# A graph layer with residual and layernorm on one core: mixes of 512 columns on four batches, and logits summed in PSUM

**Profiler page.** How to read it: one execution, slowest core, us unless ns; L and a number is a source line. 1 busy time by engine, 2 the same in 40 slices (tenths; PEclk the granted TensorE clock), 3 DMA queues, 4 the chain that set the end, 5 groups by cost and what they waited for, 6 DMA issues and landing times.

```text
span 78.2 us, 1887 instructions
## 1 busy us (share of the span) xinstructions
PE 67.7 (87%) x533; PEld 64.1 (82%) x533; DVE 66.0 (84%) x260; ACT 41.5 (53%) x94; POOL 43.3 (55%) x46
## 2 busy tenths in 40 slices
PE   3947999799999999999999999999999999993000
PEld 1307998698999999999999999999999999992000
DVE  1069998764499999999999999999999999999910
ACT  0330607867606193737556473939383735887740
POOL 6300599509699494866758494949395760600000
PEclk9999999999999999999999999999999999999955
DMA  1998106650003104545525282826303030333252
GB/s 19 196 297 242 17 0 193 184 159 8 0 0 102 36 0 137 139 137 135 168 100 172 96 245 71 226 85 191 125 9 134 0 134 16 118 134 134 100 203 99
DMA packets 9574, 8.92 MB, mean 114 GB/s; under 512 B 864, under 2 KB 9440, under 8 KB 9568
## 3 DMA queue, kind: packets, MB, share of 16 engines
q1 hardware_dynamic: 8592, 8.39, 35.1%
q10 hardware_dynamic: 976, 0.46, 2.6%
HBM read 4.65 MB, written 4.19 MB: 113 GB/s over the span
## 4 chain that ended last, share of the span: by engine, by line
PE 78%; DVE 8%; DMA 5%; ACT 2%; issue 2%; ACTq 1%; DVEq 0%
PE ps_o L341 30%; PE ps_o L346 18%; PE ps_h L328 17%; PE ps_x L319 10%; DMA adj_sb<-in_adj_dram 5%; ACT ys L273 2%; DVE count L413 2%; DVE stats L479 1%; DVE at_lo L516 1%; DVE neg_logit L453 1%; DVE neg_max L456 1%; DVE h_lo L462 1%; ACT at_hi L287 1%; PE ps_a L357 1%; DVE ts L471 1%
## 5 line engine op out<-in xcount | busy, mean ns | idle before, releaser
L220 POOL TENSOR_TENSOR zs<-xt,diag_row 128x512 f32<-128x512 f32 x16 | 20.4, 1278 | 17.6 <-PE ps_o L346 14.9
L213 POOL TENSOR_TENSOR xb<-xs,bias_sb 128x512 f32 (+1 forms) x16 | 21.2, 1332 | 0.3 <-DMA bias_sb<-in_L_gnn_bias_dram 0.3
L341 PE MATMUL ps_o<-h_hi,at_hi 128*128 128x256 f32 x64 | 19.3, 302 | 0.2 <-DVE at_lo L516 0.2
L328 PE MATMUL ps_h<-w_sb,xt 128*128 128x128 f32 x128 | 17.8, 285 | 0.4 <-DVE h_lo L462 0.4
L341 PE MATMUL ps_o<-h_hi,at_lo 128*128 128x256 f32 x64 | 18.2, 284 | 0.0
L341 PE MATMUL ps_o<-h_lo,at_hi 128*128 128x256 f32 x64 | 18.1, 283 | 0.0
L328 PEld LDWEIGHTS ps_h<-w_sb,xt 128*128 128x128 f32 x128 | 16.6, 200 | 0.8 <-issue 0.6
L346 PE MATMUL ps_o<-w_diff,zs 128*128 128x128 f32 x128 | 16.9, 275 | 0.0
L273 ACT ACTIVATE ys<-ts,shift,rstd 128x128 f32<-128x128 f32 x38 | 16.1, 482 | 0.0
L264 ACT ACTIVATE std<-mv,eps_col 128x4 f32<-128x4 f32 x16 | 4.8, 297 | 21.2 <-DVE mv L490 21.2
L346 PEld LDWEIGHTS ps_o<-w_diff,zs 128*128 128x128 f32 x128 | 15.7, 192 | 0.0
(11 more groups left out here) (66 smaller groups left out, 47.1 us busy)
## 6 DMA issues: line engine op xcount, KB each, us to landing
xs<-in_x_dram SPq DMA_DIRECT2D x15, 256.0 KB, 2.9
out_dram<-ys SPq DMA_DIRECT2D x15, 256.0 KB, 2.2
xs<-in_x_dram ACTq DMA_DIRECT2D x1, 256.0 KB, 4.3
adj_sb<-in_adj_dram SPq DMA_DIRECT2D x1, 256.0 KB, 3.7
out_dram<-ys SPq DMA_DIRECT2D x2, 128.0 KB, 1.8
w_sb<-in_L_gnn_W_dram ACTq DMA_DIRECT2D x1, 128.0 KB, 6.1
bias_sb<-in_L_gnn_bias_dram ACTq DMA_DIRECT2D x1, 64.0 KB, 6.4
e_col<-in_L_gnn_e_dram ACTq DMA_DIRECT2D x1, 0.5 KB, 4.7
```

The costliest lines, as they stand in the source:

```text
L213: pool.tensor_tensor(xb[:, g, :, :, :].rearrange("p b t f -> p (b t) f"), xs[k][:, :, :, :].rearrange("p b t f -> p (b t) f"), bias_sb[:, ...
L220: pool.tensor_tensor(zs[k % 2][:, :, :, :].rearrange("p b t n -> p b (t n)"), xt[k][:, :, :, :].rearrange("p b t n -> p b (t n)"), diag_ro ...
L328: ins = pe.matmul(ps_h[k % 2][:, t, b, :], xt[k][:, b, t, :], w_sb[:, 1, :], start=True, stop=True)
L341: pe.matmul(ps_o[k % 2][:, t, :, :], a[:, s, t, :], h[k][:, s, :, :], start=(t == 0 and s == 0 and n == 0), stop=False, skip_group_check=True)
```

**Timings so far.**

| what | value |
|---|---|
| time, median of 3 (lowest, highest) | 80.82 us (80.34, 81.26) |
| span of the profiled execution | 78.2 us |
| busy: TensorE, VectorE, ScalarE, GpSimd | 67.7, 66.0, 41.5, 43.3 us |
| busy in 36 to 50 us (14.0 us): TensorE, VectorE, ScalarE, GpSimd | 14.0, 14.0, 8.0, 9.5 us |
| chain that ended last, share of TensorE | 78% |
| ... of mix L341, diagonal L346, products L328, transposes L319 | 30%, 18%, 17%, 10% |
| end of the last matmul | 71.05 us |
| ScalarE's xt copy and h_hi copy, mean of one | 591, 597 ns |
| ScalarE's normalising (128x128), VectorE's (128x128), mean of one | 482, 334 ns |

**Computes.**

```python
# x (32, 256, 128), adj (256, 256), W (2, 128, 128), e (1, 128), bias (128)
h0 = einsum('bnf,fg->bng', x, W[0]);  h1 = einsum('bnf,fg->bng', x, W[1])
m = adj > 0
idx = cumsum(m.reshape(-1).astype(int32)) - 1      # rank of each edge
vals = e[0][idx].reshape(adj.shape)                # beyond the end: the last of e
A = softmax(where(m, vals, -9e15), axis=1)
M = eye(256)
out = einsum('ij,bjg->big', A * M, h0) + einsum('ij,bjg->big', A * (1 - M), h1) + bias
y = layernorm(x + out, eps=1e-5)                   # over the last axis
```

**Modification.** All groups stay in SBUF, each in its own place (no ring, no loop in the code), and all loads of x are issued at once, W first among ScalarE's loads. Four batches (a quad) are mixed together, one t at a time: six matmuls of 512 columns where there were twelve of 256, 16 times in all, with four ps_o buffers; the four transposes of a later group stand one behind each of the first four mix matmuls, while there are groups left. Ten groups of transposes (five before) and four of products (as before) stand ahead of the first mix. The logits are accumulated in one PSUM bank (ps_c): two f32 matmuls of 512 columns (edges absent, and late edges) ahead of the two f32r ones, in place of VectorE's two sums over 512 columns; the maximum and the exponentials read the bank. The diagonal's scaling is done in place, and ScalarE alone normalises, save for two batches of the last half.

```diff
+            def mix(k, g_next):
+                q, t = k // T, k % T
+                pe.wait_ge(h_lo_ok, 2 * q + 2)
+                if k >= 4:
+                    pe.wait_ge(summed, k - 3)
+                n = 0
+                for s in range(T):
+                    for a, h in ((at_hi, h_hi), (at_hi, h_lo), (at_lo, h_hi)):
+                        pe.matmul(ps_o[k % 4][:, :, :], a[:, s, t, :], h[:, q, s, :, :],
+                                  start=(n == 0), stop=False, skip_group_check=True)
+                        if g_next < NG and n < GB * T:
+                            if n == 0:
+                                transpose_wait(g_next)
+                            transpose(g_next, n)
+                        n += 1
+            def mix_diagonal(k):
+                q, t = k // T, k % T
+                pe.wait_ge(z_ready, 2 * q + 2)
+                for b in range(QB):
+                    ins = pe.matmul(ps_o[k % 4][:, b, :], xt[:, 2 * q + b // 2, b % 2, t, :], w_diff[:, :],
+                                    start=False, stop=True, skip_group_check=True)
                 ins.then_inc(mixed, 1)
...
+            pe.wait_ge(ident_ok, 1)
+            transposes(0)
+            transposes(1)
             pe.wait_ge(consts, 6)
             pe.wait_ge(count_ok, 1)
             pe.matmul(ps_a[:, 0:1], before[:, :], count[:, T * N - 1:T * N], start=True, stop=True).then_inc(first_ps_ok, 1)
-            transposes(0, 0, 0)
-            transposes(1, 1, 0)
+            pe.wait_ge(w_in, 16)
+            h_products(0)
+            transposes(2)
...
-            pe.wait_ge(w_in, 16)
-            h_products(0, 0)
-            transposes(2, 2, 0)
-
+            pe.wait_ge(off_edge_ok, 1)
+            pe.matmul(ps_c[:, :], ident_neg[:, :], off_edge[:, :], start=True, stop=False)
+            transposes(3)
+            pe.wait_ge(late_ok, 1)
+            pe.wait_ge(last_ok, 1)
+            pe.matmul(ps_c[:, :], ident_last[:, :], late[:, :], start=False, stop=False)
+            h_products(1)
             pe.wait_ge(owner_ok, 2)
             pe.wait_ge(placed_ok, 1)
-            pe.matmul(ps_b[:, :], owner_hi[:, :], placed[:, :], start=True, stop=False)
-            pe.matmul(ps_b[:, :], owner_lo[:, :], placed[:, :], start=False, stop=True).then_inc(sparse_ok, 1)
-            transposes(3, 3, 0)
-            h_products(1, 1)
-            transposes(RING, 0, 1)
-            h_products(2, 2)
+            pe.matmul(ps_c[:, :], owner_hi[:, :], placed[:, :], start=False, stop=False)
+            pe.matmul(ps_c[:, :], owner_lo[:, :], placed[:, :], start=False, stop=True).then_inc(logit_ok, 1)
+            transposes(4)
+            transposes(5)
+            h_products(2)
             pe.wait_ge(exp_ok, T)
...
-            h_products(3, 3)
+            transposes(6)
+            transposes(7)
+            h_products(3)
+            transposes(8)
+            transposes(9)
...
+            mix(0, T_HEAD)
+            h_products(H_HEAD)
+            mix(1, T_HEAD + 1)
+            h_products(H_HEAD + 1)
+            mix_diagonal(0)
+            mix_diagonal(1)
+            for k in range(2, NH):
+                mix(k, T_HEAD + k)
+                mix_diagonal(k)
+                if H_HEAD + k < NG:
+                    h_products(H_HEAD + k)
...
+            # ScalarE
+            copy_h_hi(1)
+            copy_xt(4)
+            copy_xt(5)
             act.wait_ge(max_ok, 1)
             for t in range(T):
-                act.activation(ex[:, t, :], neg_logit[:, t, :], ACT.Exp, bias=neg_max[:, t:t + 1], scale=-1.0,
+                act.activation(ex[:, t, :], ps_c[:, t * N:(t + 1) * N], ACT.Exp, bias=neg_max[:, t:t + 1], scale=-1.0,
...
+            for k in range(NH + 2):
+                if k + T_HEAD < NG:
+                    copy_xt(k + T_HEAD)
+                if k + H_HEAD < NG:
+                    copy_h_hi(k + H_HEAD)
+                if 1 <= k <= NH:
+                    deviation(k - 1)
+                if k >= 2:
+                    normalise(k - 2)
...
-            dve.tensor_tensor(neg_logit[:, :, :].rearrange("p t n -> p (t n)"), ps_b[:, :], late[:, :], ALU.add).then_inc(logit_ok, 1)
```

More of the change, by code:

```diff
@@ L27, in gnn_resnorm_kernel @@
     NG = B // GB
-    ROUNDS = NG // RING
-    C = GB * F
-    GC = T * C
+    QB = 4
+    NQ = B // QB
+    NH = NQ * T
     E = e.shape[1]
@@ L50, in gnn_resnorm_kernel @@
         ident_b = sb("ident_b", [P, P], bf16)
+        ident_neg = sb("ident_neg", [P, P])
+        ident_last = sb("ident_last", [P, P])
         ones = sb("ones", [P, P])
@@ L89, in gnn_resnorm_kernel @@
         at_lo = sb("at_lo", [P, T, T, P], f32r)
[L91 to L103, removed]
+        xs = sb("xs", [P, NG, GB, T, F])
+        xb = sb("xb", [P, NQ, QB, T, F])
+        xt = sb("xt", [P, NG, GB, T, P])
+        h_hi = sb("h_hi", [P, NQ, T, QB, F], f32r)
@@ L106, in gnn_resnorm_kernel @@
+        h_lo = sb("h_lo", [P, NQ, T, QB, F], f32r)
+        stats = sb("stats", [P, NH, QB, 6])
+        mv = sb("mv", [P, NH, QB, 2])
+        std = sb("std", [P, NH, QB])
+        rstd = sb("rstd", [P, NH, QB])
+        shift = sb("shift", [P, NH, QB])
         ps_x = [ps(f"ps_x{k}", [P, GB, T, P]) for k in range(2)]
         ps_h = [ps(f"ps_h{k}", [P, T, GB, F]) for k in range(2)]
-        ps_o = [ps(f"ps_o{k}", [P, T, GB, F]) for k in range(2)]
-        ps_a = ps("ps_a", [P, T * N])
-        ps_b = ps("ps_b", [P, T * N])
+        ps_o = [ps(f"ps_o{k}", [P, QB, F]) for k in range(4)]
@@ L111, in gnn_resnorm_kernel @@
+        ps_c = ps_o[1][:, :, :].rearrange("p b f -> p (b f)")
+        ps_a = ps_o[2][:, :, :].rearrange("p b f -> p (b f)")
+        ps_b = ps_o[3][:, :, :].rearrange("p b f -> p (b f)")
         owner_ps = ps_b[:, P:P + P // 2].bitcast(bf16)
-        x_in = [sem(f"x_in{k}") for k in range(RING)]
-        y_stored = [sem(f"y_stored{k}") for k in range(RING)]
+        x_in = [sem(f"x_in{g}") for g in range(NG)]
+        stored = sem("stored")
         adj_in, w_in, bias_in, e_in = sem("adj_in"), sem("w_in"), sem("bias_in"), sem("e_in")
@@ L133, in gnn_resnorm_kernel @@
         block = ctx.enter_context(nc.Block())
[L135 to L148, removed]
         WARM = 8
-        SCALE, BIAS = MIX - 1, 0
-        PEEL = 2
+        LAST = NH - 1
+        T_HEAD, H_HEAD = 10, 4
         @block.sync
         def _(sp):
[L155 to L166, removed]
-            sp.dma_start(adj_sb[:, :], adj.rearrange("(p t) j -> p (t j)", t=T)).then_inc(adj_in, 16)
[L169 to L188, removed]
@@ new lines, in _ @@
+            sp.dma_start(adj_sb[:, :], adj.rearrange("(p t) j -> p (t j)", t=T)).then_inc(adj_in, 16)
+            for g in range(NG):
+                sp.dma_start(xs[:, g], x_v[g]).then_inc(x_in[g], 16)
+            for q in range(NQ - 1):
+                sp.wait_ge(normed_s, T * (q + 1))
+                sp.dma_start(out_v[q], xb[:, q]).then_inc(stored, 16)
+            q = NQ - 1
+            sp.wait_ge(normed_s, LAST)
+            sp.dma_start(out_v[q][:, :, 0, :], xb[:, q, :, 0, :]).then_inc(stored, 16)
@@ L190, in _ @@
+            sp.wait_ge(normed_s, NH)
+            sp.dma_start(out_v[q][:, 0:2, 1, :], xb[:, q, 0:2, 1, :]).then_inc(stored, 16)
+            sp.wait_ge(normed_v, 1)
+            sp.dma_start(out_v[q][:, 2:4, 1, :], xb[:, q, 2:4, 1, :]).then_inc(stored, 16)
+            sp.wait_ge(stored, 16 * (NQ + 2))
         @block.gpsimd
@@ L225, in _ @@
             pool.wait_ge(bias_in, 16)
-            for g in range(RING):
-                add_bias(g, g, 0)
+            pool.wait_ge(late_ok, 1)
+            for g in range(3):
+                add_bias(g)
             pool.wait_ge(diag_row_ok, 1)
[L229 to L236, removed]
@@ L237, in _ @@
-            for s in range(NG + BIAS, NG + SCALE):
-                scale_by_diagonal(s - SCALE, (s - SCALE) % RING)
+            for g in range(2):
+                scale_by_diagonal(g)
+            add_bias(3)
+            for g in range(2, NG):
+                scale_by_diagonal(g)
+                if g + 2 < NG:
+                    add_bias(g + 2)
         @block.scalar
         def _(act):
-            act.dma_start(xs[0][:, :, :, :], x_v[0]).then_inc(x_in[0], 16)
+            act.dma_start(w_sb[:, :, :], W.rearrange("w f g -> f w g")).then_inc(w_in, 16)
@@ L254, in copy_h_hi @@
-            def copy_h_hi(g, k):
+                act.activation(xt[:, g], ps_x[g % 2][:, :, :, :], ACT.Copy).then_inc(xt_ready, 1)
+            def copy_h_hi(g):
+                q, half = g // 2, 2 * (g % 2)
                 act.wait_ge(h_done, g + 1)
[L257 to L272, removed]
-                        ins = act.activation(ys[k][:, b, t, :], ts[k][:, t, b, :], ACT.Identity,
-                                             bias=shift[k % 2][:, j:j + 1], scale=rstd[k % 2][:, j:j + 1])
-                ins.then_inc(normed_s, 1)
@@ L277, in _, with deviation, normalise @@
-            for g in range(3):
-                copy_xt(g, g)
```

(182 more changed lines are left out.)

128 lines of the change are left out of this document (29 added, 99 removed).

**Outcome.** The edit cost 2.6% of the run time.

| what | before | after |
|---|---|---|
| time, median of 4 (lowest, highest) | 80.70 us (80.34, 81.26) | 83.38 us (82.65, 84.11) |
| span of the profiled execution | 78.2 us | 80.7 us |
| first mix matmul | 18.02 us | 22.80 us |
| from there to the end of the last matmul | 53.03 us | 50.35 us |
| from there to the end of the span | 7.15 us | 7.55 us |

The ratio is 1.026, with a 95% interval of 1.019 to 1.033. The ratios here compare undisturbed executions alone, so they need not equal the ratio of the medians beside them.

The account below looks back on a forecast made before the run. In the steady stretch TensorE was taken to bound the kernel. The terms, -4.4 us from first mix to last matmul, +1.3 ahead of that and +0.8 at the end, sum to -2.3 us: 78.5 us, range 76.6 to 80.5.

Parts of the forecast that it names:

- the stretch ahead of the first mix: From the start to the first mix: one VectorE sum leaves, TensorE work enters; first mix at 19.3 us instead of 18.0.
- the five groups of transposes begun earlier: Transposes moved from the steady stretch to ahead of the first mix: 5 x 0.44 = 2.2 us saved behind it.
- The two copies of xt: Ahead of the first mix: ScalarE also copies two xt tiles before the exponentials; no separate size given.
- The mixes of 512 columns: Steady stretch: six matmuls of 512 columns take about 1.3 us, 0.14 less per step, 2.2 us over 16.
- The clock: Ahead of the first mix: transposes started earlier should raise TensorE from 1.2 to 2.4 GHz sooner; no separate size.
- The end: After the last deviation: ScalarE normalises four tiles, then two more, 0.43 us each; about 0.8 us more.
- The way to the other side: Before first mix: TensorE at 1.2 GHz, f32 matmuls 1.7 us each; first mix 22.3, time 81.5; slower-by-over-1% chance 0.09.

**Why the prediction was wrong.**

The forecast was 78.5 us, 2.3 us faster; measured were 83.38, 2.7 us slower than the 80.70 us of before.

**Main cause.** The changed kernel sums the logits in PSUM by two f32 matmuls of 512 columns, ahead of the first mix, where TensorE sets the pace. In its trace they take 1.35 and 0.86 us, 2.21 together. What they replace is one sum of 0.70 us on VectorE, which now sat idle for 2.07 us until the logits were done. Even those 0.70 us were hardly won: ScalarE's two copies, put ahead of the exponentials, held these up in either form, and the exponentials ended 2.48 us after the sparse matmuls, where with the sum on VectorE they ended 2.66 us after them. Put alone into the kernel before, this sum made it 1.028 times as long (1.018 to 1.038), as much as the whole change did (1.026, 1.019 to 1.033). Taken out of the changed kernel, with the loads of x held back, it brought the ratio from 1.014 to 0.994; taken out with the second group's transposes put later, from 1.034 to 1.002; in both pairs the intervals do not overlap. Taken out alone it shows no gain in time (82.54 us against 80.31, without an interval), in runs whose trace has the second group of x landing later still and TensorE longer at its lower level. An f32 matmul of 512 columns takes 0.86 us at the upper level, an f32r one 0.23. The Trainium skill says so too: "FP8 and Floating Point Precision", "TensorE Precision Notes", has true f32 as four passes through the array, and the trace comes near it, with 0.86 / 0.23 = 3.7.

**The step that failed: the stretch ahead of the first mix.** The prediction priced an f32 matmul rightly (0.9 us at 2.4 GHz, 1.7 at 1.2), and then put the whole stretch at 1.3 us longer, as one lump, without adding up TensorE's work in it. By its own prices the sum would have been 2 x 0.9 + 2.2 - 0.7 = 3.3 us at the upper level. That stretch is bound by TensorE nearly as the steady one is: before the change TensorE had been busy for 11.14 of the 13.20 us from 4.8 us to the first mix, and without a gap from 6.31 to 12.66 us. Two f32 matmuls are 2.21 us; the five groups of transposes begun earlier are another 5 x 0.44 = 2.2 us, which were booked as saved behind the first mix and as nearly free ahead of it. The first mix came 4.8 us later, not 1.3: 4.0 us of it is more work of TensorE (15.13 us where it was 11.14), 0.8 more time in which it stood still. About 2.2 us of transposes come back behind the first mix. Added up, 4.8 us later, 2.7 us won from there to the last matmul and 0.4 us more at the end make the 2.5 us by which the span grew (78.2 to 80.7). With six groups ahead in place of ten, TensorE came 0.79 us sooner from the second group's transposes to the first mix and took 1.56 us more from there to its last matmul: moving the transposes forward is a small gain, and not the loss. The two copies of xt that ScalarE makes before the exponentials were named in the prediction without a price; TensorE stood still for 0.76 us for these exponentials. No run moved the copies back. Nor did one move back the 0.44 us of transposes and 0.89 us of products that the change also put ahead of the sparse matmuls.

**The mixes of 512 columns: right way, wrong size.** The forecast was 0.14 us per step and 2.2 us in all. A step's mix fell from 1.44 to 1.38 us, 0.06 x 16 = 1.0 us. Matmuls of 256 columns took 0.12 us (1.44 / 12) and of 512 took 0.23 (1.38 / 6): nearly all of the time goes by columns, and the cost per matmul, which the prediction inferred from the f32 instructions, is about 0.01 us (2 x 0.12 - 0.23). The Trainium skill gives N / 2.4 GHz and about 2.5 ns more from the start of one matmul to the next ("TensorE: Matmul & The Clock Gate", "Wait — 56ns, not 53.3ns?"), with 215.7 ns measured at 512 columns; an estimate by it for 256 columns is 109 ns. The f32r matmuls here took 0.12 and 0.23 us, longer at both widths, and the measurement decides. Between the first mix and the last matmul 2.68 us were won where 4.4 were expected: about 2.2 of transposes moved ahead and 1.0 of the mixes, less about 0.4 us in which the first transposes among the mixes waited for ScalarE's copies of earlier groups.

**The clock.** The prediction expected TensorE to rise earlier from 1.2 to 2.4 GHz. Eight product instructions took 1.92 us at 9.33 us and 0.89 at 15.31; the change falls into the first f32 matmul, between 12.65 and 14.01 us, somewhat later than before the change, where the f32r matmul of 512 columns at 12.22 us was the last at the lower level (0.44 us). TensorE had idled until 8.00 us in its wait for the second group.

**TensorE's wait for the second group of x.** The prediction had nothing of it. With all sixteen loads issued at once the second group landed at 7.95 us, TensorE idled for 1.51 us, and the rank chain stood behind it. What this costs in time is less clear than the trace suggests. With the group's transposes put later the first mix came 1.44 us sooner, yet the ratio was 1.034 (1.024 to 1.044); with the later loads held back it was 1.014 (1.002 to 1.026), an interval that overlaps that of the whole change (1.019 to 1.033). Putting the rank chain's matmul ahead of the wait ran it 3.3 us sooner and left the ratio at 1.037. So the wait is at most a second cause, and its share is not settled.

**The end.** ScalarE's normalising at the end was forecast to cost 0.8 us more; the time from the last matmul to the end of the span grew by 0.4 us (7.15 to 7.55).

**The way to the other side**, the rival that the prediction named, had the right matmuls: the two f32 ones hold up the softmax, the first mix comes near 22.3 us (measured 22.80) and the time is 81.5 us. It was tied to TensorE staying at 1.2 GHz until the logits are done, and taken for unlikely. The second f32 matmul ran at 2.4 GHz, and the loss came all the same, because even at that level the two cost more than the sum they replace. That its first mix came near the measured one is in part luck: it priced neither the wait for the second group nor the transposes moved ahead.

**What to carry to other kernels.**

Work that moves from an engine with time to spare to one that sets the pace is paid in full, so add up the pacing engine's work for each stretch by itself, the serial start included; a shorter chain of operations is no gain where that engine's order decides when the chain goes on. An f32 matmul by a diagonal matrix is a dear way to add: in these traces it takes about four times an f32r matmul of the same width, and 0.86 us at best against 0.70 us for a sum of 512 columns on VectorE. Work put ahead "to fill gaps" needs the gaps counted first, and its loads must have landed when its turn comes. An operation taken off the chain saves its time only if nothing else, here two copies on ScalarE, holds up the next one just as long.

**What the runs showed of the hardware.**

- The landing of one load of 256 KB varies by about two microseconds from one execution to the next. With sixteen loads issued at once, the transposes of the second group started at 7.50, 8.00, 8.57 and 9.53 us in four executions, in each right after its load. With the later loads held back until that group had landed they still started at 6.87 and 7.50 us. So the later loads are at most a part of the delay; what the rest is was not tried.
- The moment at which TensorE rises from 1.2 to 2.4 GHz varies from run to run, and the profile's line of granted clock does not always show it. It stands at 9 tenths from the start in the kernel after, although eight product instructions at 9.33 us took 1.92 us and eight at 15.31 us took 0.89; in the run with the logits on VectorE alone the line has 5 tenths in the slices from 8 to 14 us. There TensorE was at its upper level at 5.55 us (four transposes took 0.63 us, and 1.08 in the changed kernel), stood still for 2.39 us until the second group had landed, and was at the lower one behind that. The durations of equal instructions are the safer reading.
